# h transposed by VectorE in 32 x 32 blocks and stored through DRAM, in place of TensorE transposes in the heads of a graph network kernel

## The edit

VectorE transposes each finished chunk of `h` in the layer, every 32 x 32 square in its place (`turn_h`). SyncE stores the squares of a chunk to DRAM in four transfers (`store_blocks`), and in step 13 of the chunk in the heads loads `hTc` from there in four transfers, whose contiguous runs are 32 floats. TensorE's `transpose_h` and ScalarE's `take_hT` are gone. The blocks lie where `hV` of `take_u` lies, so that `take_u` waits for the stores of the chunks before. A scratch of the sign search has moved. The branches for negative edges do not run.

```diff
--- before.py
+++ after.py
@@ -125,6 +125,7 @@
 RMAX = bass.bass_isa.ReduceOp.max
 LN2 = 0.6931471805599453
 MASKS = 4
+BLOCK = 32
 HUGE = 1e30
 COARSE = 1e6
 
@@ -162,6 +163,7 @@
 
         guard_dram = nc.dram_tensor("guard_scratch", (HEADS, N), F32)
         x1_dram = nc.dram_tensor("x1_scratch", (NC, P, QT * P), F32)
+        hT_dram = nc.dram_tensor("hT_scratch", (NC, P // BLOCK, P, P), F32)
         rden_dram = nc.dram_tensor("rden_scratch", (HEADS, N), F32)
 
 
@@ -191,6 +193,7 @@
         xr = work[:, 0:2 * CH].rearrange("p (b q d) -> p b q d", b=2, q=QT)
         zT = work[:, 3 * CH:4 * CH]
         V = work[:, 4 * CH:4 * CH + 2 * HEADS * P].rearrange("p (c d) -> p c d", d=P)
+        h_blocks = [work[:, 4 * CH + 2 * HEADS * P:5 * CH + 2 * HEADS * P].rearrange("p (b x) -> p b x", x=P), S[:, 2 * QT:3 * QT, :]]
         hV = work[:, 4 * CH + 2 * HEADS * P:4 * CH + 4 * HEADS * P].rearrange("p (c d) -> p c d", d=P)
 
         wsum = sb("wsum", [P, NT, KG], F32)
@@ -243,6 +246,7 @@
         assert place[0] <= NT * N
 
         biased = work[:, 2 * CH:3 * CH].rearrange("p (q d) -> p q d", q=QT)
+        sign_words = work[:, 2 * CH:3 * CH]
         slots = [S[:, 4 * i:4 * i + 4, :].rearrange("p t j -> p (t j)") for i in range(8)]
         nn, es, hTc, gate_r = slots[0:3], slots[4], slots[5:7], slots[7]
         gate_z = slots[3]
@@ -320,8 +324,7 @@
         x1_ready, x1_stored, x1c_in = sem("x1_ready"), sem("x1_stored"), sem("x1c_in")
         o_nat = sem("o_nat")
         h_ready = sem("h_ready")
-        hT_done = sem("hT_done")
-        hT_ready = sem("hT_ready")
+        h_turned, h_stored, hT_in = sem("h_turned"), sem("h_stored"), sem("hT_in")
         u_ready = sem("u_ready")
         u_pos_ready, u_neg_ready = sem("u_pos_ready"), sem("u_neg_ready")
         w_pos_ready, w_neg_ready = sem("w_pos_ready"), sem("w_neg_ready")
@@ -429,6 +432,11 @@
                 sp.dma_start(bias, ins["bias"]).then_inc(consts_in, 16)
                 sp.dma_start(dg, ins["diag"]).then_inc(xdg_in, 16)
 
+            def store_blocks(jc):
+                sp.wait_ge(h_turned, jc + 1)
+                for b in range(P // BLOCK):
+                    sp.dma_start(hT_dram[jc, :, b * BLOCK:(b + 1) * BLOCK, :], h_blocks[jc // (NC - 1)][:, b, :]).then_inc(h_stored, 16)
+
             def load_s(G):
 
                 s = first_of_group(G)
@@ -438,7 +446,8 @@
 
             for jc in range(NC):
                 for g in range(NG1):
-
+                    if g == 2 and jc >= 2:
+                        store_blocks(jc - 2)
                     sp.wait_ge(a1_used_pe, jc * NG1 + (g + 1))
                     sp.wait_ge(a1_used_act, jc * NG1 + (g + 1))
                     ahead = jc * NG1 + g + RING1
@@ -450,7 +459,10 @@
                         load_s(ahead - NC * NG1)
 
             before_w = (FILL - FILL_G) // GRP1
+            store_blocks(NC - 2)
             for G in range(RING1, before_w + RING1):
+                if G - RING1 == (FILL_Z + FILL_U) // GRP1:
+                    store_blocks(NC - 1)
                 sp.wait_ge(s_used, G - RING1 + 1)
                 load_s(G)
 
@@ -516,6 +528,13 @@
                     if s % GRP1 == GRP1 - 1 and G < RING_GROUPS:
                         sp.wait_ge(s_used, G - RING1 + 1)
                         load_s(G)
+                if it == 13:
+                    if c >= 2:
+                        sp.wait_ge(diff_ready, 2 * c - 2)
+                    sp.wait_ge(h_stored, NC * (P // BLOCK) * 16)
+                    for a in range(P // BLOCK):
+                        sp.dma_start(hTc[c % 2].rearrange("d (q a j) -> d q a j", q=QT, j=BLOCK)[:, :, a, :],
+                                     hT_dram[c, a].rearrange("d (q j) -> d q j", q=QT)).then_inc(hT_in, 16)
                 if c == 0 and it == 15:
                     store_rows()
                     load_rows(1, 1)
@@ -689,15 +708,6 @@
                 last.then_inc(gate_done, 1)
                 nc.tensor.matmul(bank[IN_N][:, :], wih[:, cell, 2, :], given, start=True, stop=True).then_inc(ni_done, 1)
 
-            def transpose_h(c):
-                if c == 0:
-                    pe.wait_ge(rows_ready, 1)
-                else:
-                    pe.wait_ge(pre_ready, 2 * c)
-                for q in range(QT):
-                    last = nc.tensor.transpose(bank[IN_N][:, q * P:(q + 1) * P], h[:, c * QT + q, :], ident[:, :])
-                last.then_inc(hT_done, 1)
-
             def turn_y(e):
                 pe.wait_ge(ysum_ready, e + 1)
                 for q in range(QT):
@@ -714,12 +724,10 @@
                         inputs(1, es)
                     if it == 16:
                         turn_y(c - 1)
-                if it == 15:
-                    transpose_h(c)
                 if it == edge_at(c):
                     if c > 0:
                         pe.wait_ge(ot_ready, c)
-                    pe.wait_ge(hT_ready, c + 1)
+                    pe.wait_ge(hT_in, (c + 1) * (P // BLOCK) * 16)
                     hidden(0, c)
                 if it == edge_at(c) + 1:
                     pe.wait_ge(sup_taken, c + 1)
@@ -967,12 +975,6 @@
                 act.wait_ge(es_done, e + 1)
                 nc.scalar.copy(es, bank[IN_N][:, :]).then_inc(es_ready, 1)
 
-            def take_hT(c):
-                act.wait_ge(hT_done, c + 1)
-                if c >= 2:
-                    act.wait_ge(diff_ready, 2 * c - 2)
-                nc.scalar.copy(hTc[c % 2], bank[IN_N][:, :]).then_inc(hT_ready, 1)
-
             def store_out(e):
                 act.wait_ge(ot_ready, e + 1)
                 act.dma_start(out_v[e], ot.rearrange("p (q d) -> p q d", q=QT)).then_inc(out_stored, 16)
@@ -990,8 +992,6 @@
                         candidate(1, 2 * c)
                     if it == 21:
                         store_out(c - 1)
-                if it == 20:
-                    take_hT(c)
                 if it == edge_at(c) + 3:
                     gates(0, 2 * c + 1)
                 if it == edge_at(c) + 6:
@@ -1113,12 +1113,19 @@
             def take_u(jc):
                 dve.wait_ge(v_ready, 2)
                 dve.wait_ge(h_ready, jc + 1)
+                dve.wait_ge(h_stored, jc * (P // BLOCK) * 16)
                 for t in range(jc * QT, (jc + 1) * QT):
                     own.step(nc.vector.tensor_tensor(hV, V, h[:, t:t + 1, :].to_broadcast([P, 2 * HEADS, P]), ALU.mult))
                     last = nc.vector.tensor_reduce(u6[:, t, :], hV, AX.X, ALU.add)
                     if t % QT < QT - 1:
                         own.step(last)
                 last.then_inc(u_ready, 1)
+
+            def turn_h(jc):
+                if jc < NC - 1:
+                    dve.wait_ge(u_ready, jc + 1)
+                nc.vector.transpose(h_blocks[jc // (NC - 1)].rearrange("p b (q j) -> p b q j", j=BLOCK),
+                                    h[:, jc * QT:(jc + 1) * QT, :].rearrange("p q (b j) -> p b q j", j=BLOCK)).then_inc(h_turned, 1)
 
 
             stats_of_x(0)
@@ -1140,13 +1147,14 @@
                 normalise(jc - 1)
                 any_signs(jc, range(3, 6))
                 take_u(jc - 1)
+                turn_h(jc - 1)
                 any_signs(jc, range(6, 8))
 
             dve.wait_ge(dve_own, own.at)
             no.step(nc.vector.tensor_scalar(bits_flat.bitcast(U32), bits_flat.bitcast(U32), 1, SIGN_BITS,
                                             ALU.logical_shift_right, ALU.bitwise_and))
-            no.step(nc.vector.tensor_copy(mm[:, 0:512], bits_flat.bitcast(I32)))
-            no.step(nc.vector.tensor_reduce(tops[:, 80:81], mm[:, 0:512], AX.X, ALU.max))
+            no.step(nc.vector.tensor_copy(sign_words, bits_flat.bitcast(I32)))
+            no.step(nc.vector.tensor_reduce(tops[:, 80:81], sign_words, AX.X, ALU.max))
             nc.vector.tensor_scalar(tops[:, 80:81], tops[:, 80:81], 1.0, None, ALU.min).then_inc(neg_found, 1)
             residual(NC - 1)
             dve.wait_ge(neg_reduced, 1)
@@ -1222,6 +1230,7 @@
             own.step(nc.vector.tensor_scalar(mvU[:, 1, :, 0:9], mvU[:, 0, :, 9:18], 1.0, None, ALU.mult), wait=False)
             nc.vector.tensor_scalar(mvU[:, 1, :, 9:18], mvU[:, 0, :, 0:9], 1.0, None, ALU.mult)\
               .then_inc(u_neg_ready, 1)
+            turn_h(NC - 1)
 
             pos, neg = scores[:, :, 0:HEADS], scores[:, :, HEADS:2 * HEADS]
             bg = tops[:, 40:40 + KG].rearrange("p (k g) -> p k g", k=HEADS)
@@ -1232,6 +1241,7 @@
 
             def scores_and_windows(some_neg):
                 if some_neg:
+                    dve.wait_ge(h_stored, NC * (P // BLOCK) * 16)
                     mask_sums(0, 21, scores)
                 else:
                     turned_sums(0, 21, 4, scores)
```

## What the kernel has to compute

```python
h = relu(layernorm(x))
x = x + relu(adj @ (h @ W) + b)                      # "layer"
h = relu(layernorm(x))
# second network: edge and node GRU cells and three attention heads
node_support = (adj - diag) @ h
edge_output  = gru(node_support, h, edge weights)
for each of 3 heads:                                  # "heads"
    hW  = h @ gat_W
    e   = leaky_relu(concat(mask_pos @ hW, mask_neg @ hW) @ a)
    att = softmax(where(adj_offdiag > 0, e, -9e15), axis=1)
    edge_support += (att * adj_offdiag) @ hW / 3
node_output = gru(edge_support, h, node weights)
x = x + de * edge_output + dn * node_output           # de = dn = diagonal of adj
# gru(x, h): r, z = sigmoid(x@Wih.T + h@Whh.T + b); n = tanh(in + r*hn); (1-z)*n + z*h
```

## The kernel as it stood

| what | value |
|---|---|
| time, median of 3 runs | 1301.35 us (1300.39 to 1301.69) |
| profiled execution | 1300.53 us, span 1298.7 us |
| TensorE matmul busy | 1284.3 us, 99% |
| VectorE busy | 1044.2 us, 80% |
| ScalarE busy | 698.0 us, 54% |
| GpSimd busy | 60.7 us, 5% |
| granted TensorE clock | 1.00 |
| DMA queue q1 (SyncE) | 218.73 MB, 48.4% of 16 engines' span |
| DMA queue q10 (ScalarE) | 5.03 MB, 1.2% |
| chain that ended last | PE 89%, DVE 7%, DMA 2%, issue 1%, ACT 1% |

### Profiler output for the unedited kernel

How to read it: one execution, slowest core, us unless ns; L and a number is a source line. 1 busy time by engine, 2 the same in 40 slices (tenths; PEclk the granted TensorE clock), 3 DMA queues, 4 the chain that set the end, 5 groups by cost and what they waited for, 6 DMA issues and landing times.

```text
span 1298.7 us, 11328 instructions
## 1 busy us (share of the span) xinstructions
PE 1284.3 (99%) x3582; PEld 580.5 (45%) x3582; DVE 1044.2 (80%) x1664; ACT 698.0 (54%) x1031; POOL 60.7 (5%) x58
## 2 busy tenths in 40 slices
PE   8999999999999999999999999999999999999998
PEld 4444444444444444444444444444444444444444
DVE  7565665841698889898989898798979897987997
ACT  6656656211365546555655456465556564564663
POOL 0000000000000100000000000000000001000100
PEclk9999999999999999999999999999999999999999
DMA  9998988937446244433534343454335343534100
GB/s 307 313 303 307 305 303 311 306 114 269 149 175 219 90 162 149 159 130 114 194 122 154 126 166 118 159 176 146 114 114 198 122 150 129 182 117 155 65 17 9
DMA packets 65365, 224.57 MB, mean 173 GB/s; under 512 B 6480, under 2 KB 16144, under 8 KB 57104
## 3 DMA queue, kind: packets, MB, share of 16 engines
q1 hardware_dynamic: 59360, 218.73, 48.4%
q10 hardware_dynamic: 5936, 5.03, 1.2%
HBM read 219.44 MB, written 4.29 MB: 172 GB/s over the span
## 4 chain that ended last, share of the span: by engine, by line
PE 89%; DVE 7%; DMA 2%; issue 1%; ACT 1%; ACTq 0%; DVEq 0%; PEldq 0%
PE bank L653 47%; PE bank L547 16%; PE bank L573 13%; PE bank L637 3%; PE bank L677 3%; DVE big L1400 2%; DVE big L1392 2%; PE bank L688 2%; PE bank L683 1%; PE bank L690 1%; DMA ring<-in_adjT 1%; PE bank L628 1%; PE bank L555 1%; ACT big L951 0%; DMA big<-guard_scratch 0%
## 5 line engine op out<-in xcount | busy, mean ns | idle before, releaser
L653 PE MATMUL bank<-big,h 128*128 128x512 f32 x1536 | 694.9, 593 | 4.1 <-DVE big L1400 3.1
L951 ACT ACTIVATE big<-big,vecs 128x512 f32<-128x512 f32 x768 | 499.3, 713 | 269.1 <-DVE big L1392 250.5
L1400 DVE TENSOR_TENSOR big<-big 128x1536 f32<-128x1536 f32 x256 | 449.0, 1754 | 14.1 <-ACT big L951 14.1
L653 PEld LDWEIGHTS bank<-big,h 128*128 128x128 f32 x1536 | 289.8, 190 | 377.0 <-issue 354.3
L1392 DVE TENSOR_SCALAR big<-big,caps 128x512 f32<-128x512 f32 x768 | 358.6, 524 | 8.0 <-ACTq L943 7.5
L573 PE MATMUL bank<-ring,h 128*128 128x512 f32 x484 | 239.1, 592 | 0.9 <-ACT sup L896 0.9
L547 PE MATMUL bank<-ring,S 128*128 128x512 f32 x512 | 221.8, 593 | 2.6 <-DMA ring<-in_adjT 1.5
L829 ACT ACTIVATE big<-ring 128x1024 fp8e4<-128x1024 f32 x128 | 131.4, 1053 | 51.9 <-DMA ring<-in_adjT 49.7
L547 PEld LDWEIGHTS bank<-ring,S 128*128 128x128 f32 x512 | 96.4, 190 | 121.6 <-issue 115.4
L573 PEld LDWEIGHTS bank<-ring,h 128*128 128x128 f32 x484 | 90.5, 190 | 108.3 <-issue 108.3
L959 ACT ACTIVATE S<-bank,small 128x512 f32<-128x512 f32 x30 | 19.0, 683 | 121.2 <-PE bank L688 121.2
(11 more groups left out here) (180 smaller groups left out, 438.6 us busy)
## 6 DMA issues: line engine op xcount, KB each, us to landing
ring<-in_adjT SPq DMA_DIRECT2D x249, 512.0 KB, 4.9
big<-in_adjT SPq DMA_DIRECT2D x64, 1024.0 KB, 4.6
big<-rden_scratch SPq DMA_DIRECT2D x8, 768.0 KB, 11.4
big<-guard_scratch SPq DMA_DIRECT2D x7, 768.0 KB, 8.0
big<-in_adjT SPq DMA_DIRECT2D x7, 512.0 KB, 6.5
x_scratch<-work ACTq DMA_DIRECT2D x8, 256.0 KB, 5.1
big<-x_scratch SPq DMA_DIRECT2D x8, 256.0 KB, 4.2
out<-big ACTq DMA_DIRECT2D x7, 256.0 KB, 5.2
```

The lines of the kernel that those rows point to most:

```text
L653: last = nc.tensor.matmul(bank[k][:, :], h[:, it, :], wgt[:, T % RING, k, :], start=(it == 0), stop=(it == NT - 1))
L951: nc.scalar.activation(expo[:, T % 2, k, :], args[:, T % 2, k, :], ACT.Exp, bias=scores[:, it, k:k + 1]).then_inc(e_ready, 1)
L1400: nc.vector.tensor_tensor(wgt[:, T % RING, :, :], expo[:, T % 2, :, :], edges[:, None, :].to_broadcast([P, HEADS, CH]), ALU.mult).then_inc ...
```

## Expected

TensorE was taken to set the end in every stage touched. 1301.35 us less 4.8 us for the transposes gave 1296.6 us; with 0.7 us allowed for what is added, the forecast was 1297.3 us, range 1295.3 to 1301.5 us.

## On the chip

The edit hardly moved the run time (+0.2%).

The changed kernel takes 1303.93 us, the median of 12 runs (1302.63 to 1306.51), beside 1301.09 us for the kernel before in 12 runs on the same chips: the ratio is 1.002, with a 95% interval of 1.0012 to 1.0028. It is slower by 2.8 us, where 4 us less was forecast. The profiled execution took 1303.97 us, with a span of 1302.0 us.

The account below looks back on a forecast made before the run.

Parts of the forecast that it names:

- 4.8 us for the 32 transposes: In the heads: removing TensorE's transposes between head products frees 4.8 us of its time, 0.6 us per chunk.
- a burst of 1.3 us of DMA time: In the layer: a chunk's stores cost 1.3 us of all engines, which the ring's 9.0 us should mostly hide.
- the way to the other side: Stores and their issue ahead of ring loads stall the layer about 1 us per chunk, masks 2 us; 1306 us.
- the outcome that it rated at 0.17: Whole kernel: a time within 0.2% of the kernel before, chance 0.17.
- 0.7 us for everything added: Whole kernel: allowance of 0.7 us in all, as the layer's store bursts should mostly vanish.

## Review

### Why the prediction was wrong

**The main cause.** The stores of a chunk, four transfers of 64 KB that SyncE issues one right after the other ahead of a ring load, make that load come late, and TensorE waits for it. Two delays add up. The load is issued late: the stores hold SyncE for 2.5 to 3.2 us, TensorE releases the buffer 2.23 us after the first of them, so the load starts 0.4 to 1.1 us late. And it lands late: 6.1 to 6.9 us after its start, where the same load took 3.3 to 4.8 us before; its own issue alone took 1.2 to 1.7 us instead of 0.33 us. The layer grew from 229.0 to 233.4 us. Without the stores of the first seven chunks the kernel took 1298.61 us, 2.9 us less than the kernel before; with them it takes 2.8 us more than the kernel before. That is 5.7 us for the stores. With the same transfers set apart, one ahead of every other ring load, it took 1299.8 us, and the load behind the first store lands in 4.2 to 4.8 us again. So neither the count of transfers nor their bytes is the cost, but that they stand in one place.

**The gain was mis-sized.** The prediction took 4.8 us for the 32 transposes on TensorE, their busy time in the groups by line. What came back in the heads, from the first to the last head product, was 3.0 us, in the changed kernel (937.9 to 934.9 us) and in every one of the six experiments (934.8 or 934.9 us). Busy time is a union of pipelined durations: four transposes of 273 ns show as 0.6 us, but delay what follows by 0.44 us. In the heads the distance between the two kernels fell from 6.74 us at the first head product to 6.30 us behind the first chunk's transposes, and by the same 0.43 to 0.45 us in each chunk after it, as far as 3.64 us in the seventh. The last chunk gave nothing: the distance was 3.19 us at the turn of the output and again 3.65 us some 20 us later, where head products no longer follow at full pace (42 in 19.45 us, 0.46 us each). VectorE sets the pace there: it works without a gap, 2.86 us for each step, and its own distance was 3.63 us ahead of the last transposes (1228.54 and 1232.17 us) and 3.64 us behind them (1242.02 and 1245.66 us), so what TensorE gained by the last transposes it waited out for VectorE. For a sum, take the pitch of the instructions or the shift of the next one, not the busy time.

**The slack was mis-sized, and one cost was not in the sum.** The prediction set the landing of a ring load, 4.9 us, against five buffers at 1.8 us, 9.0 us, and so a burst of 1.3 us of DMA time seemed to vanish in 4 us. A buffer that TensorE has released is wanted again after the four others, and a group of four matmuls takes 4 x 221.8 / 512 = 1.73 us: that gives 6.9 us, and 2.2 us above a landing of 4.7 us, the median in the layer. The trace puts it lower still. In the changed kernel the lateness and the landing of the load behind the stores sum to 6.9, 7.5, 7.2, 6.6, 7.0 and 8.0 us in the six chunks, and TensorE, which took 28.36 us for each full chunk before, lost 0.3, 1.0, 0.7, 0.3, 0.5 and 1.4 us in them: the sum less about 6.5 us. The 1.3 us were the wrong quantity besides: they are the stores' share of all 16 engines, but their 512 packets took 5.6 us to pass through the queue ahead of the load. And the sum had no term for SyncE's time to issue them, 0.51 us and more for each, 2.5 to 3.2 us for four. The profile of before had a hint of such costs, an issue of 0.33 us for each ring load in SyncE's queue, and it was not used. The prediction named stores and their issue ahead of the ring loads as the way to the other side, with 1 us a chunk for eight chunks and 2 us ahead of the masks (1306.6 us by its own terms, not 1306); the 4.4 us in the layer are 0.7 us for each of the six chunks whose stores stand there. Its fault was to rate a slower kernel at a chance of 0.09. The measured 0.2% lies on the border to the outcome that it rated at 0.17.

**Small bytes cost nothing by themselves.** That a store of 512 runs of 512 bytes disappears in a layer with a DMA share of 0.90 held: in one transfer per chunk they gave 1299.12 us. In the changed layer the DMA share even fell (0.90 to 0.88 in one stretch of 32 us, and 0.75 and 0.87 to 0.64 and 0.60 right behind four stores). That is no sign of a free queue: in 2 of those microseconds SyncE's queue moved 295 packets and 0.19 MB where it had moved 107 packets and 0.37 MB, and 273 of the 295 were the stores' small ones. As one transfer the 512 packets of a chunk passed in 2.5 us, as four in 5.6 us; why is not shown.

**Together, but not alone.** Four stores of a few bytes gave 1299.42 us, and one full store 1299.12 us, while one full and three thin ones gave 1303.53 us. What became of the ring load behind them, over six chunks in us:

| stores of a chunk | starts late by | its issue | lands in | late and landing |
|---|---|---|---|---|
| none (kernel before) | 0 | 0.33 | 3.3 to 4.8 | 3.3 to 4.8 |
| four full | 0.4 to 1.1 | 1.2 to 1.7 | 6.1 to 6.9 | 6.6 to 8.0 |
| four thin | 0 to 0.3 | 1.2 to 1.9 | 4.9 to 5.8 | 4.9 to 6.0 |
| one full | 0 | 0.34 | 4.8 to 6.6 | 4.8 to 6.6 |
| one full, three thin | 0.3 to 1.0 | 0.9 to 2.2 | 5.0 to 7.3 | 5.6 to 7.8 |
| four full, set apart (first one) | 0 | 0.33 | 4.2 to 4.8 | 4.2 to 4.8 |

Late is against the 2.61 us from the load ahead of the stores to this one that TensorE's release allows; the landing counts from the start of the issue. Only the two slow kernels go beyond 6.6 us. In the changed kernel the later landing, about 2 us, is the larger part of the delay, and the later start, 0.4 to 1.1 us, the smaller. Behind the thin stores the load's issue was as long as behind the full ones, and still it landed about 1.2 us sooner: that part goes with the bytes of the stores or with the later start. How it divides between these two stays open, since no run held SyncE for 3 us without the bytes.

**The way into the masks.** From the last layer product to the first mask product there were 22.8 us before, 23.5 us without the stores and 24.5 us with them. The first 0.7 us are a transpose of 0.71 us that VectorE does ahead of the last residual. The other microsecond goes with the stores of the seventh chunk, which SyncE issues there: VectorE waits for the residual's own store, and that landed later. Its wait in the kernel before:

```profile
248.79 0.24 DVE L1198 MEMSET work<- 128x224 uint32 x1 [1.36 <-DMA x_scratch<-work]
```

And after:

```profile
255.97 0.24 DVE L1206 MEMSET work<- 128x224 uint32 x1 [2.79 <-DMA x_scratch<-work]
```

The prediction saw this wait for stores ahead of the masks only in its other case, and allowed 0.7 us for everything added. TensorE's wait there grew from 0.7 to 2.4 us.

**Another engine's queue.** With the stores issued by GpSimd the layer took 230.5 us, as without stores (230.3 us). The Trainium skill, "DMA: Bandwidth & Descriptors", section "Rules for kernel authors", says that spreading transfers over the engines that issue them brings no bandwidth and "only saves sequencer issue time". This trace agrees as far as issue time goes: the ring loads started 2.61 us apart in this place, as in the kernel before, and landed in 4.0 to 4.9 us; that it brings no bandwidth no run here shows. It does not single out issue time as the cost, since GpSimd's stores also moved in larger packets and at another moment. The kernel as a whole still took 1302.18 us (ratio 1.0005, 0.9996 to 1.0015), mainly because GpSimd came 4.5 us late to a reduction that VectorE needs.

### What to carry to other kernels

An engine that feeds a ring has a time budget of its own. Before transfers are put into its program, set the time that they take to issue beside the step in which it would have waited anyway, and ask how late the next load will land with their packets ahead of it; then put several transfers into several steps. The slack of a ring of n buffers is at most n - 1 groups less the landing time. A low DMA share behind small stores does not mean that the queue is free. And what a removed instruction gives back is its pitch, which a busy time overstates where instructions overlap.

### What was not expected of the hardware

- The time to issue a transfer went with the transfers and hardly with their runs or bytes: 0.54 us (median) for one of 512 runs and 256 KB, 0.51 us (median) for one of 128 runs of 8 bytes, 0.57 us (median) for one of 128 runs of 512 bytes; four of the last in a row took up to 3.2 us. GpSimd took 0.69 us.
- The ring load right behind four such issues took 1.2 to 1.9 us to issue instead of 0.33 us, whether they held 64 KB or 1 KB each; behind one issue it took 0.33 to 0.34 us.
- The 512 packets of a chunk passed in 2.5 us as one transfer and in 5.6 us as four, and the DMA share meanwhile was as low as 0.60.
- VectorE's transpose of 128x512 floats in 32 x 32 squares took 0.71 us.
